# Second expert layer of a two-layer adaLN model: three phases over 48 tiles, or six groups of eight tiles with up and down parts interleaved

## The chip, the cores and the metric

One core of one Trainium2 chip runs the whole program. The metric is the device time of one execution in microseconds (us), the median of several runs. Engines: PE is TensorE (PEld its weight loads), DVE VectorE, ACT ScalarE, POOL GpSimd, SP SyncE.

## The reference, cut to what matters

The model has 2 x 1024 tokens of width 128 and two layers, each with a mixer over time and a mixture of experts behind it. The change lies in the second mixture: 16 experts of hidden width 256, two for each token.

```python
scores = einsum('btd,nd->btn', x, router_w) + router_bias
topv, topi = top_k(scores, 2)
weights = softmax(topv)
mag  = einsum('td,ndh->tnh', fx, bank_mag)
freq = einsum('td,ndh->tnh', fx, bank_freq)
hidden  = tanh(mag) * cos(softplus(freq) + 0.1 + bank_phase)
out_all = einsum('tnh,nhd->tnd', hidden, bank_down)
out = sum over the two chosen experts of out_all * weights
out = out * rsqrt(mean(out * out) + 1e-6) * norm_w
```

Everything is float32. The kernel computes only the chosen experts: the 4096 pairs of a token and an expert are sorted by expert and padded to 48 tiles of 128 rows, so that a tile has one expert.

## The kernel before, in words

`adaln_two_layers` is written out by hand, one block for each engine; an engine executes its list in the written order, and semaphores tie the lists together. PSUM has eight banks of 128 x 512 floats.

The second expert layer runs in three phases over the 48 tiles (ST1 = 48; a pair is two tiles, a group GT = 4 tiles).

Up phase. POOL gathers a tile's 128 rows from HBM (`take_rows`, L469) into a ring of eight slots (xl1). PE transposes a pair (`turn_pair`, L1477), ACT copies it to SBUF (`copy_xt1`, L966), and PE multiplies it with the two experts' weights (`up_pair`: freq L1485, mag L1490). Ahead of each product PE reads the tile's expert number from SBUF into a register. ACT takes |freq| of a pair from PSUM (`freq_abs`, L971) and copies mag (`mag_copy`, L976). DVE adds the phase to max(freq, 0), tile by tile (`take_up`, L2012, which also reads the expert's number). Softplus is max(x, 0) + ln(1 + exp(-|x|)): ACT does `soft_exp` (L980) and `soft_log` (L984) on a group, DVE adds it (`argument`, L2021), finds the whole turns (`whole_turns`, L2028) and takes them off (`part_turns`, L2034). The phase runs as a hardware loop (`Fori`) on PE, ACT and DVE; freq and mag of all 48 tiles stay in SBUF.

Sine phase. ACT loads the table set of tanh and sine once (L1018) and does both in place for twelve groups (`trig`, L1015 and L1016). SP's load of the 2 MB of down weights (down_s, L444) waits until the last tile has been taken up, since down_s lies over the space of phase_s and of weights that are used up by then.

Down phase. DVE multiplies tanh and sine of a group (`hidden`, L2065), PE transposes the product of a pair (`turn_h1`, L1510), DVE copies it to SBUF (`copy_ht`, L2070), PE multiplies (`down_pair`, L1521, into bank 6 or 7 by turns), DVE copies the result into a ring of eight (`copy_y`, L2078), and POOL scatters each tile's rows to HBM (`put_rows`, L475). The loops run on PE and DVE. When every put has landed, SP loads the rows back in token order (y1, L437), and DVE and ACT mix the two experts, normalise and store.

Of the kernel before, what the change touches and what calls it, by code (L numbers as in the profile page):

```python
# [12 lines left out]
P = 128  # L13
# [22 lines left out]
XR = 8  # L36
# [4 lines left out]
NG = ST1 // GT  # L41
# [15 lines left out]
SCORE = (SQ1, XT1)  # L57
W0, W1 = 3, 4
# [23 lines left out]
def adaln_two_layers(nc, x, consts, vecs, w_in, conv_rows, w_x, w_dt, w_out, w1, b1, w2, b2, wmod,  # L82
# [9 lines left out]
    with ctx:  # L92
# [96 lines left out]
        freq, e = place("freq", [P, ST1, H1], at=f0_at)  # L189
# [44 lines left out]
        down_s, e = place("down_s", [P, E1, FK1, C], at=w_end - E1 * H1 * 4)  # L234
        assert e <= w_end
# [4 lines left out]
        y0_at = e  # L240
        y0 = [None, None]
# [20 lines left out]
        mag, e = place("mag", [P, ST1, H1], at=w_end)  # L262

        xl1, e = place("xl1", [P, XR, C], at=h_at)
        xt1, e = place("xt1", [P, 2, 2 * P], at=e)
        assert e <= hT_at
        ys1, e = place("ys1", [P, XR, C], at=h_at)
        ht1, e = place("ht1", [P, 2, 2 * H1], at=e)
        assert e <= hT_at
        fabs, e = place("fabs", [P, 2, GT, H1], at=hT_at)  # L270
# [73 lines left out]
        def _(sp):  # L344
# [108 lines left out]
        def _(pool):  # L453
# [137 lines left out]
            for j in range(ST1):  # L591
                take_rows(1, j, xl1, XR)
            for j in range(ST1):
                put_rows(1, j, ys1, j // 2)

        @block.scalar
        def _(act):
# [362 lines left out]
            act.sem_inc(S["theta1"], 2)  # L960
            act.sem_inc(S["mag_sb1"], 2)

            def copy_xt1(p, u):

                act.wait_ge(S["xt_ps1"], p * 2 + 4)
                nc.scalar.activation(xt1[:, u, :], ps[:, u, 0:2 * P], ACT.Copy).then_inc(S["xt_sb1"], 1)  # L966

            def freq_abs(p, u, q):

                act.wait_ge(S["freq_ps1"], p + 1)  # L970
                nc.scalar.activation(fabs[:, q, 2 * u:2 * u + 2, :].rearrange("p a h -> p (a h)"), bank(2 + 2 * u), ACT.Abs).then_inc(S["up_abs1"], 1)  # L971

            def mag_copy(p, u):

                act.wait_ge(S["mag_ps1"], p + 1)
                nc.scalar.activation(mag[:, bass.ds(p * 2, 2), :].rearrange("p a h -> p (a h)"), bank(3 + 2 * u), ACT.Copy).then_inc(S["mag_sb1"], 1)  # L976

            def soft_exp(g, q):
                act.wait_ge(S["up_abs1"], g * 2 + 2)
                nc.scalar.activation(fabs[:, q, :, :], fabs[:, q, :, :], ACT.Exp, scale=-2 * PI).then_inc(S["soft_e1"], 1)  # L980

            def soft_log(g, q):
                act.wait_ge(S["soft_e1"], g + 1)
                nc.scalar.activation(fabs[:, q, :, :], fabs[:, q, :, :], ACT.Ln, bias=1.0).then_inc(S["soft_l1"], 1)  # L984

            def up_group(g, q, g1=None, last=False):

                act.wait_ge(S["theta1"], g + 1)
                freq_abs(g * 2, 0, q)
                if not last:  # L990
                    copy_xt1(g * 2 + 2, 0)
                if g1 is not None:
                    soft_exp(g1, 1 - q)
                mag_copy(g * 2, 0)
                if g1 is not None:
                    soft_log(g1, 1 - q)
                freq_abs(g * 2 + 1, 1, q)
                if not last:
                    copy_xt1(g * 2 + 3, 1)
                mag_copy(g * 2 + 1, 1)  # L1000

            copy_xt1(0, 0)
            copy_xt1(1, 1)
            up_group(0, 0)
            with act.Fori(0, NG // 2 - 1) as i:
                for q in range(2):
                    up_group(i * 2 + (q + 1), 1 - q, g1=i * 2 + q)
            up_group(NG - 1, 1, g1=NG - 2, last=True)
            soft_exp(NG - 1, 1)
            soft_log(NG - 1, 1)  # L1010

            def trig(g):

                gs = bass.ds(g * GT, GT)
                nc.scalar.activation(mag[:, gs, :], mag[:, gs, :], ACT.Tanh)  # L1015
                nc.scalar.activation(freq[:, gs, :], freq[:, gs, :], ACT.Sin, scale=-TURN).then_inc(S["trig1"], 1)  # L1016

            act.preload_act_table_set(SILU_TANH_SIN)  # L1018
            act.wait_ge(S["mag_sb1"], 2 + 2 * NG)
            act.wait_ge(S["turned1"], NG - 1)  # L1020
            with act.Fori(0, NG - 1) as g:
                trig(g)
            act.wait_ge(S["turned1"], NG)
            trig(NG - 1)
# [19 lines left out]
            act.preload_act_table_set(LOG_EXP)  # L1044
# [8 lines left out]
        def _(pe):  # L1053
# [419 lines left out]
            def turn_pair(i, j):  # L1473

                for t in (j, j + 1):
                    pe.wait_ge(loaded[t % XR], i * 16 + 16 * (rounds(1, t % XR) + t // XR + 1))
                    nc.tensor.transpose(ps[:, j // 2 % 2, t % 2 * P:(t % 2 + 1) * P], xl1[:, t % XR, :], ident).then_inc(S["xt_ps1"], 1)  # L1477
# [22 lines left out]
            for p in range((ST1 - XR) // 2, ST1 // 2):  # L1500
                up_pair(p, p % 2)
                if p + 2 < ST1 // 2:
                    turn_pair(0, 2 * p + 4)
# [675 lines left out]
```

## Time and profile before

| | us |
|---|---|
| three runs | 721.39, 735.26, 736.58 |
| median | 735.26 |
| the profiled execution | 722.88 |
| its span | 721.0 |

The profile is that of one execution; its times are microseconds from the start of its span. "Busy" is the time in which an engine executes. The clock column (PEclk) is the TensorE clock that was granted in a stretch, as a share of full speed. The chain of waits is the work that ended last, followed back step by step: at each step to what released it, or to the instruction ahead of it on its engine. "Issue" is time in which an engine waited for nothing that the profile shows. "Another core or an unknown queue" is what is left where no releaser was found; only one core runs here.

### The profile page before, as it was taken

Reading aid. Unit: us, or ns where it says so; the run is one execution under the profiler, and the core shown is the slowest. Engines: PE = TensorE matmul, PEld = TensorE weight load, DVE = VectorE, ACT = ScalarE, POOL = GpSimd, SP = SyncE. Lnnn points to the kernel's source line nnn. Section 1 sums busy time; section 2 is a strip of 40 time slices with the busy share of each in tenths; the row PEclk is TensorE's granted clock in tenths of the full one; section 3 lists DMA queues with packets and bytes.
Section 4 is the critical chain, followed back from the end, with each engine's and each line's share of the span. In section 5 each row is a group of like instructions: output and inputs, shape, how many; then the busy total and the mean of one; then the engine's idle time right before and its main releaser. Section 6 shows DMA issues by size and latency. Waiting matters only on the chain.

```text
span 721.0 us, 9280 instructions
## 1 busy us (share of the span) xinstructions
PE 548.3 (76%) x2190; PEld 335.3 (46%) x2191; DVE 465.2 (65%) x847; ACT 339.6 (47%) x680; POOL 424.1 (59%) x324
## 2 busy tenths in 40 slices
PE   7689799989988999757576794778977777577820
PEld 3233234334433435447566791346535555466610
DVE  5777988998897997614522344456814777745517
ACT  3757636845763552222122235746416777950005
POOL 3477999988997892166465544300076771276750
PEclk8989989989988899878899888989877999787865
DMA  6323444333233220246456654000211121311125
GB/s 181 135 97 108 135 132 164 98 107 121 94 128 103 88 59 16 76 114 182 155 180 172 187 167 128 0 1 1 59 48 36 44 37 11 128 40 40 47 72 141
DMA packets 45438, 69.06 MB, mean 96 GB/s; under 512 B 6162, under 2 KB 25460, under 8 KB 45268
## 3 DMA queue, kind: packets, MB, share of 16 engines
q1 hardware_dynamic: 39828, 57.17, 25.7%
q0 software_dynamic: 5568, 11.41, 6.1%
q8 instruction: 17, 0.28, 0.2%
q14 instruction: 25, 0.20, 0.1%
HBM read 59.45 MB, written 9.11 MB: 95 GB/s over the span
## 4 chain that ended last, share of the span: by engine, by line
PE 49%; DVE 13%; issue 11%; ACT 9%; another core or an unknown queue 6%; DMA 5%; POOL 4%; DVEq 2%; ACTq 1%; SPq 1%; POOLq 0%
PE ps L1180 12%; PE ps L1325 5%; PE ps L1336 4%; PE ps L1143 4%; DVE hs L1820 4%; PE ps L1174 4%; PE ps L1521 3%; PE ps L1376 2%; POOL y_dram L475 2%; PE ps L1485 2%; PE ps L1510 2%; PE ps L1087 2%; DVE prod L1830 1%; ACT ps L709 1%
## 5 line engine op out<-in xcount | busy, mean ns | idle before, releaser
L521 POOL TENSOR_TENSOR bu<-uT,b_sb 128x1024 f32<-128x1024 f32 x62 | 145.9, 2375 | 1.9 <-DMA b_sb<-b_rows 1.7
L475 POOL DMA_INDIRECT y_dram<-ys,rows_i x87 | 89.7, 1031 | 95.3 <-DVE ys L1903 39.6
L1180 PE MATMUL ps<-prod,cst 128*128 128x512 f32 x256 | 130.2, 654 | 3.2 <-DVE yT L1840 3.2
L469 POOL DMA_INDIRECT xl<-h_dram,rows_i x87 | 90.4, 1039 | 68.9 <-DVE rows_i L1704 36.1
L709 ACT ACTIVATE ps<-dtT,neg_a 128x512 f32<-128x512 f32 x128 | 85.3, 684 | 54.3 <-DVE hs L1820 53.4
L532 POOL TENSOR_TENSOR prod<-hs,c_sb 128x1024 f32<-128x1024 f32 x32 | 76.6, 2395 | 23.5 <-PE ps L1180 14.9
L1180 PEld LDWEIGHTS ps<-prod,cst 128*128 128x128 f32 x256 | 50.3, 207 | 82.7 <-issue 77.9
L1820 DVE TENSOR_TENSOR_SCAN hs<-ps,carry,bu 128x512 f32<-128x512 f32 x64 | 77.5, 1262 | 4.5 <-ACT ps L709 4.5
L1820 DVE TENSOR_TENSOR_SCAN hs<-ps,bu 128x512 f32<-128x512 f32 x64 | 73.9, 1203 | 7.2 <-ACT ps L709 7.0
L1336 PE MATMUL ps<-w_s,ht 128*128 x312 | 50.8, 315 | 32.9 <-ACT ht L842 16.6
L842 ACT ACTIVATE ht<-ps,b1T 128x128 f32<-128x128 f32 x78 | 24.6, 364 | 90.5 <-PE ps L1325 44.5
L1336 PEld LDWEIGHTS ps<-w_s,ht 128*128 128x128 f32 x312 | 45.2, 223 | 37.1 <-issue 37.1
L1893 DVE TENSOR_SCALAR ht<-ps,b1T 128x128 f32<-128x128 f32 x78 | 23.8, 346 | 57.7 <-remote 26.5
L1174 PE MATMUL ps<-bc_f,sel_f 32*128 32x512 f32 x64 | 40.6, 717 | 20.1 <-DVE prod L1830 13.9
L1521 PE MATMUL ps<-down_s,ht 128*128 x192 | 39.5, 350 | 17.6 <-issue 8.9
L1325 PE MATMUL ps<-xt,w1r 128*128 128x128 f32 x312 | 47.1, 301 | 0.8 <-issue 0.8
L1485 PE MATMUL ps<-mf_s,xt 128*128 x96 | 31.1, 451 | 21.1 <-issue 18.2
L1325 PEld LDWEIGHTS ps<-xt,w1r 128*128 128x128 f32 x312 | 44.0, 218 | 1.1 <-issue 1.1
L1521 PEld LDWEIGHTS ps<-down_s,ht 128*128 128x128 f32 x192 | 32.2, 241 | 25.3 <-issue 24.6
L2012 DVE SCALAR_TENSOR_TENSOR freq<-ps,phase_s 128x256 f32 (+1 forms) x48 | 20.3, 423 | 35.4 <-ACT fabs L971 19.7
L1094 PE MATMUL ps<-ones_b 128*128 128x512 bf16 x104 | 33.9, 476 | 11.3 <-DMA y0b<-y_dram 7.2
L1830 DVE TENSOR_TENSOR prod<-hs,ps 128x1024 f32<-128x1024 f32 x32 | 38.3, 1196 | 4.2 <-PE ps L1174 2.9
(293 smaller groups left out, 935.4 us busy)
## 6 DMA issues: line engine op xcount, KB each, us to landing
b_sb<-b_rows SPq DMA_DIRECT2D x31, 512.0 KB
w1r<-in_w SPq DMA_DIRECT2D x39, 256.0 KB
c_sb<-b_rows SPq DMA_DIRECT2D x32, 256.0 KB, 3.7
mf_s<-in_mf SPq DMA_DIRECT2D x16, 256.0 KB
w_s<-in_w SPq DMA_DIRECT2D x9, 256.0 KB, 4.0
h_dram<-h_tok SPq DMA_DIRECT2D x8, 256.0 KB
phase_s<-in_phase SPq DMA_DIRECT2D x16, 128.0 KB
down_s<-in_down SPq DMA_DIRECT2D x1, 2048.0 KB, 7.3
```

The lines of the kernel that those rows point to most:

```text
L469: pool.indirect_dma_start(xl[:, j % slots, :], None, h_dram[l], bass.IndirectOffsetOnAxis(ap=rows_i[:, 0, j:j + 1], axis=0)).then_inc(load ...
L475: pool.indirect_dma_start(y_dram[l], bass.IndirectOffsetOnAxis(ap=rows_i[:, 1, j:j + 1], axis=0), ys[:, j % XR, :], None).then_inc(saved[j ...
L521: nc.gpsimd.tensor_tensor(bu[:, g % RING, :, :], uT[:, c % 2, :, :], b_sb[:, k % BRING, g % 2, :].unsqueeze(1).broadcast_to([P, ND, CHUNK] ...
L532: nc.gpsimd.tensor_tensor(prod[:, g % RING, :, :], hs[:, g % RING, :, :], c_sb[:, k % CRING, :].unsqueeze(1).broadcast_to([P, ND, CHUNK]), ...
L709: nc.scalar.activation(decay_of(g, d), dtT[:, c % 2, d, :], ACT.Exp, scale=neg_a[:, d, n:n + 1]).then_inc(S["a_ready"], 1)
L1174: nc.tensor.matmul(bank(C_BANK), sel_f[:, n // 2, :], bc_f[:, c % 2, :], start=True, stop=True).then_inc(S["row_ps"], 1)
L1180: last = nc.tensor.matmul(bank(Y_BANK + d), ident, prod[:, g % RING, d, :], start=n == 0, stop=n == NS - 1)
L1325: last = nc.tensor.matmul(ps[:, b, at:at + P], w1r[:, j % WR, k * P:(k + 1) * P], xt0[:, j % 2, :], start=True, stop=True)
L1336: last = nc.tensor.matmul(ps[:, 6 + j % 2, 0:C], ht0[:, j % 2, k * P:(k + 1) * P], w2_s[:, bass.ds(e, 1), k, :].rearrange("p a c -> p (a c ...
L1485: last = nc.tensor.matmul(ps[:, 2 + 2 * u, t * H1:(t + 1) * H1], xt1[:, u, t * P:(t + 1) * P], mf_s[:, bass.ds(e[t], 1), H1:2 * H1].rearra ...
L1521: last = nc.tensor.matmul(ps[:, 6 + u, t * C:(t + 1) * C], ht1[:, u, (t * FK1 + k) * P:(t * FK1 + k + 1) * P], down_s[:, bass.ds(e, 1), k, ...
L1820: nc.vector.tensor_tensor_scan(hs[:, g % RING, d, :], decay_of(g, d), bu[:, g % RING, d, :], carry[:, d, n:n + 1] if c % 2 else 0.0, ALU.m ...
```

## The change

The layer now goes through six groups of eight tiles (GS = 8, NGS = 6) and seven stages, all written out without loops. Stage g holds the up part of group g and the sine and down part of group g - 1. The rings of freq, |freq| and mag hold two groups. The parts that change with it:

- PE: transposes four tiles at a time (`turn_rows`) into the one bank TURN1; two banks each for freq and mag; HT1 in banks 5 and 6; down has the single bank 7.
- ACT: `mag_tanh` takes tanh straight from PSUM, in place of the copy and the tanh in place; the table set is switched twice in each stage, tanh and sine ahead of a stage's pairs, log and exp behind them.
- POOL: 24 takes ahead, then a put and a take by turns, then the last 24 puts.
- SP: down_s has a place of its own and is loaded once the first layer's rows are read back (some 80 us ahead of the first take); PE waits for it once at the layer's start.

On DVE, in the up phase's loop before, the steps of three groups (the g of take_up, g - 1 of argument, g - 2 of the two turns) stand between each other. `freq<-ps,phase_s` is take_up, `route<-freq` whole_turns, `freq<-route,freq` part_turns, `freq<-fabs,freq` argument:

```order
L2028 TENSOR_SCALAR route<-freq 128x1024
L1886 ISA
L1886 TENSOR_LOAD tile_i
L1886 ISA x2
L2012 ISA
L2012 REGISTER_ALU
L2012 SCALAR_TENSOR_TENSOR freq<-ps,phase_s 128x256
L2033 REGISTER_ALU
L2034 SCALAR_TENSOR_TENSOR freq<-route,freq 128x1024
L2020 ISA
L2021 SCALAR_TENSOR_TENSOR freq<-fabs,freq 128x1024
```

A single half group passes in each turn, with a take_up between two of its steps. In a stage after, at the end of one stage and the start of the next (ht and ys are copy_ht and copy_y; the line numbers are those of the changed kernel):

```order
L2051 TENSOR_TENSOR hd_170<-mag,freq 128x1024
L2056 COPY ht_167<-ps 128x512 x2
L2065 COPY ys_169<-ps 128x256 x2
L2034 SCALAR_TENSOR_TENSOR freq<-fabs,freq 128x1024 x2
L2040 TENSOR_SCALAR route<-freq 128x1024 x2
L2045 SCALAR_TENSOR_TENSOR freq<-route,freq 128x1024 x2
L1898 TENSOR_LOAD tile_i
L1898 ISA x2
L2026 ISA
L2026 SCALAR_TENSOR_TENSOR freq<-ps,phase_s 128x256
```

The two arguments of a group now stand behind the last two copies of y of the group ahead, and all six steps of the sine stand ahead of the stage's first take_up.

On PE, in the down phase's loop before, each pair's down product (`ps<-down_s,ht`) stands between the transposes of hidden (`ps<-cst,hd`) of its neighbours:

```order
L1521 MATMUL ps<-down_s,ht_168 128x128
L1521 ISA
L1521 MATMUL ps<-down_s,ht_168 128x128
L1507 REGISTER_ALU
L1510 MATMUL ps<-cst,hd_170 128x128 x4
L1516 REGISTER_ALU
L1309 ISA
L1309 TENSOR_LOAD tile_i
L1309 ISA x2
L1521 ISA
L1521 MATMUL ps<-down_s,ht_168 128x128
```

In a stage after, the transposes of four gathered tiles (`ps<-cst,xl`), of two pairs of hidden, and then the third up pair (`ps<-mf_s,xt`, L1488 freq and L1494 mag):

```order
L1478 MATMUL ps<-cst,xl_168 128x128 x4
L1508 MATMUL ps<-cst,hd_170 128x128 x8
L1308 TENSOR_LOAD tile_i
L1308 ISA x2
L1308 TENSOR_LOAD tile_i
L1308 ISA x2
L1488 ISA
L1488 MATMUL ps<-mf_s,xt_166 128x256
L1488 ISA
L1488 MATMUL ps<-mf_s,xt_166 128x256
L1494 ISA
L1494 MATMUL ps<-mf_s,xt_166 128x256
```

The up pair has moved between the transposes of hidden and the first down product, which comes next in the list.

On ACT, at the end of a stage after and the start of the next, where before the loop had no table load at all:

```order
L985 ACTIVATE fabs<-ps 128x512
L993 ACTIVATE mag<-ps 128x512
L998 ACTIVATE freq<-freq 128x1024
L1022 ACT_TABLE_LOAD
L1004 ACTIVATE fabs<-fabs 128x1024 x2
L1007 ACTIVATE fabs<-fabs 128x1024 x2
L1012 ACT_TABLE_LOAD
L985 ACTIVATE fabs<-ps 128x512
L993 ACTIVATE mag<-ps 128x512
```

The exponentials and logarithms of both half groups (L1004, L1007) have moved between two table loads, behind the sine (L998).

The diff, cut:

```diff
-        freq, e = place("freq", [P, ST1, H1], at=f0_at)
+        freq, e = place("freq", [P, 2, GS, H1], at=f0_at)
+        fabs, e = place("fabs", [P, 2, GS, H1], at=e)
+        mag, e = place("mag", [P, 2, GS, H1], at=e)
...
-        down_s, e = place("down_s", [P, E1, FK1, C], at=w_end - E1 * H1 * 4)
-        assert e <= w_end
+        down_s, e = place("down_s", [P, E1, FK1, C], at=w_end)
...
+            sp.dma_start(down_s[:, :, :, :], down).then_inc(S["in_down"], 16)
             for c in range(NCHUNK):
                 save_rows(1, c)
-            sp.wait_ge(S["up_sb1"], ST1 + GT)
-            sp.dma_start(down_s[:, :, :, :], down).then_inc(S["in_down"], 16)
...
-            for j in range(ST1):
+            for j in range(AHEAD1):
                 take_rows(1, j, xl1, XR)
             for j in range(ST1):
                 put_rows(1, j, ys1, j // 2)
+                if j + AHEAD1 < ST1:
+                    take_rows(1, j + AHEAD1, xl1, XR)
...
+                nc.scalar.activation(pair_of(mag, p), bank(MAG1 + p % 2), ACT.Tanh).then_inc(S["mag_sb1"], 1)
...
+            for g in range(NGS + 1):
+                act.preload_act_table_set(SILU_TANH_SIN)
+                for i in range(GS // 2):
+                    p = g * (GS // 2) + i
+                    if g < NGS:
+                        freq_abs(p)
+                        mag_tanh(p)
+                        if p % 2 == 0 and 2 <= p < ST1 // 2 - 2:
+                            copy_xt1(p // 2 + 1)
+                    if g and i % 2:
+                        sines(2 * (g - 1) + i // 2)
+                act.preload_act_table_set(LOG_EXP)
+                if g < NGS:
+                    soft_logs(g)
...
+                if p:
+                    pe.wait_ge(S["dn_sb1"], p + 2)
...
+                        last = nc.tensor.matmul(ps[:, DOWN1, t * C:(t + 1) * C], ht1[:, p % 2, (t * FK1 + k) * P:(t * FK1 + k + 1) * P],
...
+            turn_rows(0)
+            turn_rows(1)
+            for g in range(NGS + 1):
+                u, d = g * (GS // 2), (g - 1) * (GS // 2)
+                if g < NGS:
+                    up_pair(u)
+                    up_pair(u + 1)
+                if g:
+                    turn_h1(d)
+                    turn_h1(d + 1)
+                if g < NGS:
+                    up_pair(u + 2)
+                if g:
+                    down_pair(d)
+                if g < NGS:
+                    up_pair(u + 3)
+                if g:
+                    down_pair(d + 1)
+                    turn_h1(d + 2)
+                    turn_h1(d + 3)
+                    down_pair(d + 2)
+                    down_pair(d + 3)
...
+            for g in range(NGS + 1):
+                u, d, k = g * (GS // 2), (g - 1) * (GS // 2), 2 * (g - 1)
+                if g:
+                    argument(k)
+                    argument(k + 1)
+                    whole_turns(k)
+                    whole_turns(k + 1)
+                    part_turns(k)
+                    part_turns(k + 1)
+                if g < NGS:
+                    take_up(u)
+                    take_up(u + 1)
+                if g:
+                    hidden(k)
+                    copy_ht(d)
+                    copy_ht(d + 1)
+                if g < NGS:
+                    take_up(u + 2)
+                if g:
+                    copy_y(d)
+                if g < NGS:
+                    take_up(u + 3)
+                if g:
+                    copy_y(d + 1)
+                    hidden(k + 1)
+                    copy_ht(d + 2)
+                    copy_ht(d + 3)
+                    copy_y(d + 2)
+                    copy_y(d + 3)
```

The wait on `dn_sb1` lets `down_pair(p)` into the one down bank only when `copy_y(p - 1)` has emptied it; `turn_rows` of the next group stands behind every second `up_pair`, inside it.

## Rows read from the trace of the kernel before

**Rows 1.** Windows: start:end, length, busy of each engine, PEclk, DMA share, GB/s.

```profile
555.00:616.00 61.00, 42.12 (x176) 32.71 (x176) 44.26 (x68) 45.74 (x77) 31.46 (x27) 0.94 0.21 33
616.00:623.00 7.00, 2.23 (x8) 1.43 (x8) 5.72 (x7) 6.99 (x8) 0.00 (x0) 0.51 0.63 264
...
636.00:680.00 44.00, 34.43 (x180) 29.57 (x181) 25.02 (x39) 4.88 (x5) 32.10 (x29) 0.77 0.12 42
```

**Rows 2.** Chain of waits, the layer's start: start, length, what.

```profile
523.17 1.10 POOL xl L469
...
525.82 0.94 POOL xl L469
...
527.06 2.30 DMA xl<-h_dram,rows_i
```

**Rows 3.** Chain of waits, the up loop.

```profile
557.90 1.66 issue
559.55 1.13 PE ps L1485 x4
560.68 0.86 PE ps L1490 x4
...
572.24 1.14 PE ps L1485 x4
```

**Rows 4.** Chain of waits, between the phases.

```profile
614.33 7.34 DMA down_s<-in_down
```

**Rows 5.** Chain of waits, the down loop and the layer's end.

```profile
638.00 2.24 PE ps L1521 x8
...
649.91 0.89 issue
650.80 2.24 PE ps L1521 x8
...
673.63 0.71 PE ps L1521 x4
...
674.66 0.71 PE ps L1521 x4
675.36 0.44 PE ps L1510 x4
...
696.11 2.23 DMA y_dram<-ys,rows_i
...
699.69 0.36 SPq L437
```

**Rows 6.** Instruction groups of DVE, 523 to 698: busy, mean ns | idle before.

```profile
L2012 DVE SCALAR_TENSOR_TENSOR freq<-ps,phase_s 128x256 f32 x40 | 16.9, 423 | 15.4 <-issue 10.9 <-ACT fabs L971 4.2
L2070 DVE COPY ht<-ps 128x512 f32<-128x512 f32 x24 | 16.5, 687 | 6.4 <-PE ps L1510 5.5 <-remote 0.9
...
L2021 DVE SCALAR_TENSOR_TENSOR freq<-fabs,freq 128x1024 f32 x10 | 12.2, 1222 | 4.4 <-ACT fabs L984 2.6 <-issue 1.7
...
L2078 DVE COPY ys<-ps 128x256 f32<-128x256 f32 x24 | 10.1, 422 | 30.5 <-remote 13.7 <-PE ps L1521 12.3 <-issue 4.3
L2065 DVE TENSOR_TENSOR hd<-mag,freq 128x1024 f32 x8 | 9.8, 1220 | 0.4
...
L2028 DVE TENSOR_SCALAR route<-freq 128x1024 f32 x10 | 6.8, 683 | 0.0
```

**Rows 7.** Instruction groups of ACT, the same stretch.

```profile
L971 ACT ACTIVATE fabs<-ps 128x512 f32<-128x512 f32 x24 | 14.3, 597 | 13.5 <-issue 8.4 <-PE ps L1485 4.2 <-DVE freq L2021 0.7
L984 ACT ACTIVATE fabs<-fabs 128x1024 f32<-128x1024 f32 x12 | 12.7, 1060 | 0.0
...
L1018 ACT ACT_TABLE_LOAD x1 | 1.3, 1283 | 0.0
```

**Rows 8.** Chain of waits, shares by line: 300 to 434, then 515 to 721.

```profile
by line: PE ps L1325 25.0%; PE ps L1336 23.8%; another core or an unknown queue 23.7%; issue 12.2%; ACT ht L842 3.5%; ACTq L839 2.7%; DMA xl<-h_dram,rows_i 2.3%; PE ps L1314 2.1%; PE ps L1087 1.3%; POOL xl L469 0.9%; POOL y_dram L475 0.7%; 
...
by line: issue 20.1%; PE ps L1521 12.0%; PE ps L1485 6.6%; POOL y_dram L475 6.1%; PE ps L1510 6.1%; another core or an unknown queue 5.9%; PE ps L1490 3.8%; DMA down_s<-in_down 3.6%; DVEq L1886 3.0%; PE ps L1087 2.8%; DMA y1b<-y_dram 2.7%; 
```

More of the change, by code:

```diff
@@ L973, in mag_copy @@
-            def mag_copy(p, u):
-                act.wait_ge(S["mag_ps1"], p + 1)
[L976 to L1016, printed above, removed]
@@ new lines, in mag_tanh, with sines @@
+            def mag_tanh(p):
+                g = p // (GS // 2)
+                act.wait_ge(S["mag_ps1"], p + 1)
+                if g >= 2:
+                    act.wait_ge(S["hid1"], 2 * (g - 1))
+                nc.scalar.activation(pair_of(mag, p), bank(MAG1 + p % 2), ACT.Tanh).then_inc(S["mag_sb1"], 1)
+            def sines(k):
+                act.wait_ge(S["turned1"], k + 1)
+                nc.scalar.activation(both(freq, k), both(freq, k), ACT.Sin, scale=-TURN).then_inc(S["trig1"], 1)
@@ new lines, in soft_logs @@
+            def soft_logs(g):
+                for k in (2 * g, 2 * g + 1):
+                    act.wait_ge(S["up_abs1"], 2 * k + 2)
+                    nc.scalar.activation(both(fabs, k), both(fabs, k), ACT.Exp, scale=-2 * PI).then_inc(S["soft_e1"], 1)
+                for k in (2 * g, 2 * g + 1):
+                    act.wait_ge(S["soft_e1"], k + 1)
+                    nc.scalar.activation(both(fabs, k), both(fabs, k), ACT.Ln, bias=1.0).then_inc(S["soft_l1"], 1)
+            copy_xt1(0)
+            copy_xt1(1)
@@ L2050, in _ @@
-            take_group(0, 0)
-            take_group(1, 1, g1=0)
-            with dve.Fori(0, NG // 2 - 1) as i:
-                for q in range(2):
-                    take_group(i * 2 + (q + 2), q, g1=i * 2 + (q + 1), g2=i * 2 + q)
-            whole_turns(NG - 2, 0)
-            part_turns(NG - 2, 0)
-            argument(NG - 1, 1)
-            whole_turns(NG - 1, 1)
-            part_turns(NG - 1, 1)
-            def hidden(g, q):
-                gs = bass.ds(g * GT, GT)
-                dve.wait_ge(S["trig1"], g + 1)
-                nc.vector.tensor_tensor(hd1[:, q, :, :], mag[:, gs, :], freq[:, gs, :], ALU.mult).then_inc(S["hid1"], 1)
@@ new lines, in argument, with whole_turns @@
+            def argument(k):
+                dve.wait_ge(S["soft_l1"], k + 1)
+                dve.wait_ge(S["up_sb1"], GT * (k + 1))
+                nc.vector.scalar_tensor_tensor(out=both(freq, k), in0=both(fabs, k), scalar=1.0 / (2 * PI), in1=both(freq, k),
+                                               op0=ALU.mult, op1=ALU.add).then_inc(S["theta1"], 1)
+            def whole_turns(k):
+                dve.wait_ge(S["theta1"], k + 1)
+                nc.vector.tensor_scalar(hold[:, k % 2, :, :], both(freq, k), MAGIC, None, ALU.add).then_inc(S["whole1"], 1)
@@ new lines, in part_turns, with hidden @@
+            def part_turns(k):
+                dve.wait_ge(S["whole1"], k + 1)
+                nc.vector.scalar_tensor_tensor(out=both(freq, k), in0=hold[:, k % 2, :, :], scalar=-MAGIC, in1=both(freq, k),
+                                               op0=ALU.add, op1=ALU.subtract).then_inc(S["turned1"], 1)
+            def hidden(k):
+                dve.wait_ge(S["trig1"], k + 1)
+                nc.vector.tensor_tensor(hd1[:, k % 2, :, :], both(mag, k), both(freq, k), ALU.mult).then_inc(S["hid1"], 1)
@@ L2080, in down_steps @@
-            def down_steps(p, g, stored, last=False):
-                for h in range(XR // 2):
-                    if h % 2 == 0 and not (last and h):
-                        hidden(g + (h // 2 + 1), 1 - h // 2)
-                    if not (last and h == XR // 2 - 1):
-                        copy_ht(p + (h + 1), (h + 1) % 2)
-                    copy_y(p + h, h, stored)
-            hidden(0, 0)
-            copy_ht(0, 0)
-            down_steps(0, 0, None)
-            with dve.Fori(0, ST1 // XR - 2) as i:
-                down_steps(i * (XR // 2) + XR // 2, i * 2 + 2, i + 1)
```

165 lines of the change are left out of this document (66 added, 99 removed).

## The prediction

> **What bounds the kernel now.** I read the windows over the second expert layer first, then its chain of waits, then the instruction groups of VectorE and ScalarE. The layer runs from the first take at 523.17 [rows 2] to SP's load of y1 at 699.69 [rows 5], 176.5 us, and no engine fills it. In the up phase (555 to 616) PE is busy 42 us of 61, DVE 44 and ACT 46; in the down phase (636 to 680) PE 34 us of 44, POOL 32, DVE 25 and ACT nearly nothing [rows 1]. The granted clock differs too: 0.94 of full speed in the up phase, 0.77 in the down phase [rows 1], where each round of the loop starts with eight matmuls that take 2.24 us [rows 5].
>
> Eight tiles take 12.69 us in the up loop (559.55 to 572.24 [rows 3]) and 12.80 us in the down loop (638.00 to 650.80 [rows 5]): 25.5 us for both. Between the phases nothing useful happens on PE for most of 7 us: the window 616 to 623 holds 2.23 us of PE work at a clock of 0.51 [rows 1], while down_s needs 7.34 us to land after its issue at 614.33 [rows 4]. In both loops the chain hops between PE, ACT and DVE: a DVE step ends, PE spends 1.66 us on reading two expert numbers, then multiplies [rows 3]; in the down loop that is 0.89 us for one [rows 5].
>
> **The change, part by part.** The bubble between the phases goes, worth at most the 7.34 us of down_s [rows 4]: that load now stands ahead of the layer, and it has the whole second mixer's time to land. What remains is whether a stage, the up part of eight tiles and the down part of eight others in one list, is shorter than the 25.5 us that both cost apart. The places are the same, the waits differ, so I walk once through a stage in the new order. DVE is the engine that never gets free to run ahead; s = 0 is its first argument, and all durations are from [rows 6] unless named.
>
> 1. argument x2, whole_turns x2, part_turns x2: part_turns is the same operation on the same shape as argument, so 2 x (1.22 + 0.68 + 1.22) = 6.24. Four take_up at 0.42: 7.9. hidden(k) 1.22: 9.15. All that time PE has only the two up pairs of the stage, done before, and stands for about 4 us.
> 2. PE turns the two pairs of hd1 (0.44 each [rows 5]): 10.0. up_pair(u+2) follows, freq 0.86 and mag 0.86 [rows 3]: 11.75; down_pair(d) some 1.2 (eight matmuls, 2.24 at the low clock [rows 5], half of it at the high): 13.0; copy_y 0.42: 13.4.
> 3. up_pair(u+3) 1.72 and four turns of rows 0.44: 15.1. down_pair(d+1) 1.2: 16.4; copy_y(d+1): 16.8. The Abs of the same pair (0.60 [rows 7]) and its take_up lie beside this.
> 4. hidden(k+1), behind copy_y(d+1) in DVE's list, 1.22: 18.0. Turn 0.44, copy_ht 0.69: 19.15. Expert read 0.89, two tiles of down from 673.63 to 675.37 = 1.74 [rows 5]: 21.8. copy_y 0.42: 22.2. There is one down bank now, so down_pair(d+3) waits for that copy: 0.89 + 1.74 + 0.42 = 3.05, stage end at 25.2.
>
> So a stage at the high clock costs P = 25.2 us, against 25.5 of the two loops: the interleave fills the engines' idle time with the same length of chain, since hidden, turn, copy and down of two half groups follow each other in one list, and the second bank that overlapped two down pairs is gone.
>
> ScalarE now changes its table twice in a stage, 12 loads more than the 2 of before. One costs 1.28 us [rows 7]. Its work in a stage, by the rows' means, is four Abs and four Tanh of 0.60, two Sin, two Exp and two Ln of 1.06, two copies of at most 0.6 and two loads: about 15 us; it ends some 4 us ahead of the next argument, so I cost the loads at nothing. If that cover were gone, all 12 would cost 15 us. The Trainium skill, "ScalarE: Activation LUTs", section "What ACT_TABLE_LOAD costs", speaks against this change: a switch of set costs the load and a drain of similar length, about 2.66 us, and work is to be grouped by set. The trace agrees on the load. By the page's figure a stage would hold 5.3 us of switches, an estimate, which the same slack still covers to within a microsecond or two; the sum stays.
>
> POOL has eight takes and eight puts in a stage. Takes start 1.24 us apart (the take at 525.82 and the next one, whose transfer the chain enters at 527.06 [rows 2]); with a put like a take that is 20 us, under P. PE's list, DVE's and ACT's lose the loops' branches and counters; the code becomes long instead. What that does is bounded by rows of the two ways of writing in this kernel: in the stretch 515 to 721 the chain puts 5.9% (12 us of 206) to "another core or an unknown queue", in the first expert layer, which is unrolled, 23.7% of 134 us, or 32 [rows 8]. I take nothing for it on either side, as the walk holds none of the 12 us that the loops pay; the ends are 12 us of gain in the walk's own comparison (already in it) and about 30 us of loss. The Trainium skill, "Runtime: NRT & Kernel Launch", section "Instruction fetch mechanics", has it the other way: straight code is fetched ahead, a taken branch can stall, and unrolling is preferred; by that the sum would stay at the walk. The rows speak against it as far as they go, since the stops are larger where the code is straight, but they don't name a cause.
>
> The clock is the term I can't read off. The PE work on the chain of a stage is 0.88 + 1.72 + 1.2 + 2.16 + 1.2 + 0.44 and about 1.4 in the two last pairs, 9.0 us, which doubles at the low clock: P is between 25.2 and 34.2. The stage mixes the two phases, with the long stand of point 1 added, so I take the mean of 0.94 and 0.77 [rows 1]: 0.86, which is the low level in 28% of the time, 2.5 us. P = 27.7.
>
> The start: group 0 has to fill first, and its first up pair stands behind the turn of tile 7. Take 2 starts at 525.82, take 7 five times 1.24 later, at 532.0, and lands 2.30 after that [rows 2], 534.3; turning, copying and reading bring up(0) to about 536.4. Four pairs, two at 1.72, two at twice that for the low clock, and 1.1 for reading experts between them: 11.4. Then Abs, Tanh, a table load, two Exp, one Ln, 5.7 us [rows 7]: the first argument at 553 (549 at the high clock, 557 at the low). The last stage has no up part: the same walk without it ends at 23.4, with 2.8 of low clock for its share of 0.77, and the last put's issue, landing and SP's wake need 3.9 us more (3.6 of it from 696.11 to 699.69 [rows 5]): together 30.1. Sum: 553 + 5 x 27.7 + 30.1 = 721.6 against 699.7, +22 us. Against the profiled execution, 722.88, that gives 744.8. The runs shown have a median of 735.26, so that execution is at their lower end; I forecast 747, two above the sum.
>
> **The rivals.** All in the same sum; at P = 23.9, without low clock in the last stage, nothing changes.
>
> *The parts overlap (faster).* DVE's list is less of a chain than I walk, PE works ahead in every stand, and the stage falls to POOL's 20 us: 553 + 100 + 27.3 = 680, -19 us, 704. For it: PE, DVE and ACT are each busy under 75% of either phase [rows 1], and ACT idles in the whole down phase. Against: DVE executes in its written order, and hidden(k+1) stands behind copy_y(d+1). It decides from P under 21.
>
> *The clock stays up (no change).* P = 25.2 and a high clock at the end: 553 + 126 + 27.3 = 706.3, +7 us, 730. For it: 0.94 in the up loop with similar gaps of 1 to 2 us [rows 1, 3]. Against: 0.77 where PE is busier.
>
> *The unrolled list stops (much slower).* PE halts some 3 us and more in each stage as in the first expert layer: 30 us on top of the 22, 775. For it: rows 8. Against: that layer also streams weights, which this one doesn't. It decides from one stop per stage of over 3 us.
>
> *The change doesn't do what it says:* the ring waits (rings of two groups, puts 24 tiles behind takes) run the stages one after the other, without overlap; then a stage costs the walk plus the two up pairs ahead of it, 3.4 us, P = 31: 738.1 at the end, +38, 761. For it nothing in the rows; it goes into the upper end.
>
> **How the numbers follow.** The forecast, +13 to +30 (P of 26.5 to 29.3), has 0.40; overlap 0.20; the clock staying up 0.24; stops and no overlap together 0.16. About 2%, 14.5 us, is what a measurement can tell from no change. Faster is the overlap case: 0.20. The same is the high clock and the lower edge of the forecast, 0.30; slower is the rest, 0.50. Cases of both signs hold most of the chance; the forecast's own range is 736 to 756, and the one that should hold 8 times in 10 reaches from the overlap at 705 to just above the stops, 782.
>
> **What would show it.** In the changed profile: the spacing of the pairs of argument on DVE gives P directly (27.7; 25.2 with a granted clock near 1; 20 if POOL is packed). PE should idle about 4 us ahead of the first turn of hd1 in each stage, with "DVE hd" as its releaser; DVE should wait for PE ahead of each of the two last copies of y; ACT should end its Ln ahead of the argument that takes it, with table loads of 1.28 us. The gap between the phases should be gone and down_s should land long ahead. I am wrong if ACT ends last, if PE's stops are put to an unknown queue, or if P is under 24.

## The result and the profile after

The changed kernel takes 757.7 us (median of ten runs, 748.0 to 766.6), the kernel before 724.25 (ten runs): the ratio is 1.042, 95% interval 1.036 to 1.048. It is slower, by 33 us in the medians and by 30 us in the ratio. The medians take all runs, the ratios of this document only those of the faster of two states that the runs fall into, and the profiles shown of the change, e5, e6 and e10 are of slower ones.

The profiled execution took 763.36 us, near the upper end of the ten, 40.5 more than that of before. The layer itself, from the first take at 530.71 to the first of SP's loads of y1 at 741.02, took 210.3 against 176.5, 33.8 more. The first take is 7.5 us later than before, which is no effect of the change's order: with the same code ahead of the layer it lay between 519 and 533 in the runs below.

The windows over the changed layer, cut at the first argument of each stage on DVE (fill, five full stages, the last stage without an up part), answer to [rows 1]:

```profile
530.71:561.91 31.20, 22.53 (x76) 13.53 (x74) 3.66 (x10) 11.79 (x17) 21.64 (x23) 0.78 0.18 47
561.91:590.99 29.08, 17.09 (x77) 14.32 (x78) 15.41 (x24) 16.08 (x20) 12.54 (x13) 0.72 0.10 28
590.99:625.77 34.78, 22.33 (x92) 18.01 (x90) 15.68 (x26) 14.11 (x18) 18.47 (x17) 0.70 0.12 33
625.77:655.74 29.97, 17.89 (x82) 13.63 (x80) 15.58 (x25) 13.88 (x18) 15.67 (x14) 0.78 0.16 31
655.74:683.96 28.22, 19.61 (x88) 16.05 (x88) 15.53 (x25) 14.11 (x18) 14.14 (x13) 0.80 0.15 31
683.96:711.54 27.58, 19.27 (x80) 15.68 (x80) 15.39 (x25) 13.51 (x17) 9.67 (x8) 0.75 0.06 20
711.54:741.43 29.89, 12.37 (x48) 10.41 (x48) 12.96 (x18) 3.40 (x3) 11.61 (x10) 0.50 0.07 23
```

The full stages take 29.1, 34.8, 30.0, 28.2 and 27.6 us, the fill 31.2, the last 29.5 (the window above ends with the second of SP's loads, at 741.43). The granted clock is 0.70 to 0.80 in the full stages, under the 0.94 of the up loop [rows 1], and 0.50, all at the low level, in the last. No engine is busy for more than 70% of a full stage. Both halves of the old layer cost 25.5 us a group of eight tiles; the bubble of [rows 4] is gone.

Two of the full stages show the list undisturbed, the fourth and the fifth. In the fourth (the timeline; start, length, engine, line, tiles, and in brackets the idle time before and what ended it):

```profile
655.74 2.35 DVE L2034 SCALAR_TENSOR_TENSOR freq<-fabs,freq 128x1024 f32<-128x1024 f32 x2
...
659.21 2.35 DVE L2045 SCALAR_TENSOR_TENSOR freq<-route,freq 128x1024 f32<-128x1024 f32 x2
...
664.16 1.26 DVE L2051 TENSOR_TENSOR hd<-mag,freq 128x1024 f32<-128x1024 f32 x1 [0.99 <-ACT freq L998]
...
665.48 1.09 PE L1508 MATMUL ps<-cst,hd 128*128 128x128 f32 x8 [3.32 <-issue]
...
667.12 2.07 PE L1488 MATMUL ps<-mf_s,xt 128*128 x4 [0.55 <-issue]
...
668.98 1.78 PE L1494 MATMUL ps<-mf_s,xt 128*128 x4
...
671.49 1.03 PE L1488 MATMUL ps<-mf_s,xt 128*128 x4
671.69 0.42 DVE L2065 COPY ys<-ps 128x256 f32<-128x256 f32 x1 [0.53 <-PE ps L1520]
...
674.75 0.42 DVE L2065 COPY ys<-ps 128x256 f32<-128x256 f32 x1 [0.26 <-issue]
...
675.09 1.21 DVE L2051 TENSOR_TENSOR hd<-mag,freq 128x1024 f32<-128x1024 f32 x1
...
676.27 2.00 ACT L1004 ACTIVATE fabs<-fabs 128x1024 f32<-128x1024 f32 x2
...
678.18 1.99 ACT L1007 ACTIVATE fabs<-fabs 128x1024 f32<-128x1024 f32 x2
...
680.16 0.42 DVE L2065 COPY ys<-ps 128x256 f32<-128x256 f32 x1 [1.82 <-PE ps L1520]
...
681.48 2.10 PE L1520 MATMUL ps<-down_s,ht 128*128 x8 [1.35 <-DVE ys L2065]
...
683.62 0.42 DVE L2065 COPY ys<-ps 128x256 f32<-128x256 f32 x1 [3.03 <-PE ps L1520]
```

The six steps of the sine and the take-ups bring the end of the first hidden to 665.42, 9.7 us after the stage's start. PE has waited 3.3 us for it; its third up pair then runs at the low clock (0.54 granted there), 3.6 us from 667.12 to 670.76, where the fourth pair at 671.49 takes 1.03 for its freq half. The first copy of y ends at 672.1 and the second at 675.2, and only then comes the second hidden. From there the chain is hidden, turn, copy, down, copy, down, copy. The Ln of the next group ends at 680.2, 3.8 us ahead of the argument at 683.96 that needs it.

In the chain of waits, the stages before that hold something else, called stops below:

```profile
539.61 2.43 DMA xl<-h_dram,rows_i
...
594.92 2.18 another core or an unknown queue
...
619.46 10.24 another core or an unknown queue
629.75 2.88 another core or an unknown queue
...
738.71 2.23 DMA y_dram<-ys,rows_i
741.43 0.50 SPq L439
```

2.18 us early in the second full stage, 10.24 from 619.46 across its end and 2.88 behind that in the third, 15.3 together (two smaller ones, 1.10 and 0.69, follow the first), with the same releaser as in [rows 8]: none that the profile knows. In the groups, PE's idle time ahead of the transposes of hidden and the table loads answer to [rows 6, 7]:

```profile
L1508 PE MATMUL ps<-cst,hd 128*128 128x128 f32 x96 | 17.5, 341 | 32.4 <-DVE hd L2051 24.1 <-issue 8.3
...
L1012 ACT ACT_TABLE_LOAD x7 | 9.0, 1283 | 0.1
L1022 ACT ACT_TABLE_LOAD x7 | 9.0, 1283 | 0.1
```

### The profile page after: what moved, and what is told of

Its sections match the earlier page's. It is cut to its first block, busy times and chain, and to the rows that moved or that the text cites. A ratio compares the mean times of both kernels' runs of the same rounds, so it can differ in the third digit from the quotient of the medians.

```text
span 761.6 us, 8856 instructions
## 1 busy us (share of the span) xinstructions
PE 563.6 (74%) x2190; PEld 343.3 (45%) x2190; DVE 469.2 (62%) x846; ACT 344.5 (45%) x668; POOL 422.4 (55%) x324
## 4 chain that ended last, share of the span: by engine, by line
PE 50%; DVE 16%; issue 11%; ACT 9%; another core or an unknown queue 7%; DMA 3%; POOL 2%; DVEq 1%; ACTq 1%; SPq 1%; POOLq 0%
PE ps L1179 11%; DVE hs L1832 5%; PE ps L1142 4%; PE ps L1324 4%; PE ps L1335 4%; PE ps L1520 4%; PE ps L1488 3%; PE ps L1173 3%; PE ps L1494 2%; PE ps L1375 2%; PE ps L1508 2%; DVE prod L1842 1%; PE ps L1086 1%; ACT ps L712 1%
## 5 line engine op out<-in xcount | busy, mean ns | idle before, releaser
L476 POOL DMA_INDIRECT y_dram<-ys,rows_i x87 | 92.3, 1061 | 131.6 <-DVE ys L2065 76.9
L470 POOL DMA_INDIRECT xl<-h_dram,rows_i x87 | 87.4, 1004 | 67.2 <-DVE rows_i L1716 38.4
L1335 PE MATMUL ps<-w_s,ht 128*128 x312 | 48.8, 306 | 33.6 <-ACT ht L845 17.6
L845 ACT ACTIVATE ht<-ps,b1T 128x128 f32<-128x128 f32 x78 | 24.6, 364 | 88.5 <-remote 42.5
L1335 PEld LDWEIGHTS ps<-w_s,ht 128*128 128x128 f32 x312 | 43.5, 216 | 38.0 <-issue 37.9
L1173 PE MATMUL ps<-bc_f,sel_f 32*128 32x512 f32 x64 | 39.0, 691 | 19.8 <-DVE prod L1842 16.0
L1520 PE MATMUL ps<-down_s,ht 128*128 x192 | 39.5, 366 | 16.8 <-DVE ys L2065 8.2
L2026 DVE SCALAR_TENSOR_TENSOR freq<-ps,phase_s 128x256 f32<-128x256 f32 x48 | 19.4, 421 | 49.2 <-issue 25.9
L1093 PE MATMUL ps<-ones_b 128*128 128x512 bf16 x104 | 37.2, 513 | 11.9 <-DMA y0b<-y_dram 7.1
L1520 PEld LDWEIGHTS ps<-down_s,ht 128*128 128x128 f32 x192 | 35.0, 261 | 21.9 <-issue 21.1
L985 ACT ACTIVATE fabs<-ps 128x512 f32<-128x512 f32 x24 | 14.3, 598 | 64.1 <-PE ps L1488 46.8
L1508 PE MATMUL ps<-cst,hd 128*128 128x128 f32 x96 | 17.5, 341 | 32.4 <-DVE hd L2051 24.1
```

The lines of the kernel that those rows point to most:

```text
L470: pool.indirect_dma_start(xl[:, j % slots, :], None, h_dram[l], bass.IndirectOffsetOnAxis(ap=rows_i[:, 0, j:j + 1], axis=0)).then_inc(load ...
L476: pool.indirect_dma_start(y_dram[l], bass.IndirectOffsetOnAxis(ap=rows_i[:, 1, j:j + 1], axis=0), ys[:, j % XR, :], None).then_inc(saved[j ...
L1093: nc.tensor.matmul(bank(b).rearrange("p (a c) -> p a c", c=P), ones_b[:, :], ones_b[:, :].unsqueeze(1).broadcast_to([P, CT, P]), start=Tru ...
L1173: nc.tensor.matmul(bank(C_BANK), sel_f[:, n // 2, :], bc_f[:, c % 2, :], start=True, stop=True).then_inc(S["row_ps"], 1)
L1335: last = nc.tensor.matmul(ps[:, 6 + j % 2, 0:C], ht0[:, j % 2, k * P:(k + 1) * P], w2_s[:, bass.ds(e, 1), k, :].rearrange("p a c -> p (a c ...
L1520: last = nc.tensor.matmul(ps[:, DOWN1, t * C:(t + 1) * C], ht1[:, p % 2, (t * FK1 + k) * P:(t * FK1 + k + 1) * P], down_s[:, bass.ds(e, 1) ...
```

## The experiments

Each kernel was timed beside the kernel before; a stage's length is the distance of the first arguments on DVE in its profile. "Undisturbed" are the full stages without a stop of several us in the chain.

| run | us, median | ratio to before, 95% interval | full stages, us |
|---|---|---|---|
| the change | 757.7 | 1.042 (1.036 to 1.048) | 29.1 34.8 30.0 28.2 27.6 |
| e1 one table set | 752.1 | 1.037 (1.021 to 1.052) | 26.3 28.6 31.7 29.8 28.5 |
| e2 two down banks | 746.0 | 1.031 (1.017 to 1.045) | 28.1 32.0 27.2 26.3 27.0 |
| e3 second hidden ahead | 750.4 | 1.041 (1.029 to 1.053) | 27.3 34.3 31.4 28.1 25.1 |
| e4 idle matmuls | 744.6 | 1.030 (1.020 to 1.040) | 28.8 29.1 29.1 27.9 27.7 |
| e5 no gather, no scatter | 733.0 | 1.013 (1.006 to 1.021) | 26.5 27.0 27.0 27.7 27.0 |
| e6 before, no loops | 720.2 | 0.989 (0.984 to 0.994) | |
| e7 = e2 + e3 | 739.9 | 1.024 (1.016 to 1.032) | 31.0 31.1 28.7 22.5 21.4 |
| e8 = e7 + idle matmuls | 727.7 | 1.009 (1.005 to 1.014) | 26.2 31.1 28.1 22.6 21.9 |
| e9 no gather | 737.9 | 1.022 (1.015 to 1.028) | 26.8 27.1 27.4 27.1 27.6 |
| e10 no scatter | 745.3 | 1.029 (1.020 to 1.038) | 27.1 27.8 27.5 27.8 27.0 |
| e11 = e6, no gather, no scatter | 679.3 | 0.942 (0.938 to 0.945) | |
| e12 = e8, no gather, no scatter | 700.6 | 0.967 (0.959 to 0.975) | 21.7 22.2 21.8 21.9 21.7 |

**e1, one table set.**

```diff
+            act.preload_act_table_set(SILU_TANH_SIN)
             for g in range(NGS + 1):
-                act.preload_act_table_set(SILU_TANH_SIN)
...
-                nc.scalar.activation(both(fabs, k), both(fabs, k), ACT.Exp, scale=-2 * PI).then_inc(S["soft_e1"], 1)
+                nc.scalar.activation(both(fabs, k), both(fabs, k), ACT.Tanh, scale=-2 * PI).then_inc(S["soft_e1"], 1)
```

> The changed kernel with one table set through the whole layer: the Exp and Ln of softplus are left out and a Tanh on the same data stands in their place, so 12 of the 14 loads of 1.28 us are gone and ScalarE's work is otherwise as long. Theory (a stage is the chain of DVE's list and PE, ScalarE ends some 4 us ahead): undisturbed stages stay at 27.6 to 28.3 us, the time at 748 to 762. Rival (the switches stand on the path, at 1.3 or at 2.7 us each): stages of 25.0 to 25.6 or of 22.5 us, 15 to 30 us less in all, about 727 to 742.

Measured: 752.1, and the intervals of e1 and of the change overlap. The full stages without a stop of over 1 us take 26.3, 28.6, 29.8 and 28.5 us, those of the change 29.1, 28.2 and 27.6. Twelve loads fewer bought nothing that can be measured; they stood beside the chain.

**e2, two banks for down.**

```diff
-TURN1, FREQ1, MAG1, HT1, DOWN1 = 0, 1, 3, 5, 7
+TURN1, FREQ1, MAG1, HT1, DOWN1 = 0, 1, 3, 5, (7, 4)
...
-                if p:
-                    pe.wait_ge(S["dn_sb1"], p + 2)
+                if p >= 2:
+                    pe.wait_ge(S["dn_sb1"], p + 1)
```

> The changed kernel with two banks for down, by turns; the second is taken from mag, which keeps one. Theory: the last down pair no longer waits for the copy of the one ahead of it; 0.9 of reading an expert and 0.4 of copy leave the chain, 1.3 to 1.8 us a stage, 8 to 11 us over six stages, and the one mag bank costs under 0.5 a stage: stages of about 26.5 us, 745 to 750. Rival (PE's clock or POOL sets the stage): no change, 752 to 762; if the mag bank is the tighter one, slower than 760.

Measured: 746.0, undisturbed stages of 26.3 to 27.2 us and a last stage of 27.2 instead of 29.5: some 1 to 2.3 us a stage, as the chain has it. The intervals of the times overlap.

**e3, the second hidden ahead.**

```diff
-                    if g and i % 2:
-                        sines(2 * (g - 1) + i // 2)
+                    if g and i == 1:
+                        sines(2 * (g - 1))
+                        sines(2 * (g - 1) + 1)
...
                     copy_ht(d + 1)
+                    hidden(k + 1)
                 if g < NGS:
                     take_up(u + 2)
                 if g:
                     copy_y(d)
+                    copy_ht(d + 2)
...
                     copy_y(d + 1)
-                    hidden(k + 1)
-                    copy_ht(d + 2)
```

> The changed kernel with the second sine and the second hidden of a stage moved ahead: ACT does both sines behind the second pair, DVE does both hidden steps ahead of the third take_up, and the transposes and copies of the third and fourth pair stand behind the first and second down pair. Theory (the order of DVE's list makes the chain: hidden(k+1) waits behind copy_y(d+1)): hidden 1.2, turn 0.4 and copy_ht 0.7 with their waits leave the end of the chain, 3 to 5 us a stage, stages of 23 to 25 us, 725 to 738. Rival (the clock sets the length, whatever the order): the stage keeps within 1 us of 28, 750 to 760.

Measured: 750.4, a miss in the time. The one undisturbed full stage, the fifth, takes 25.1 us, and the last 26.6 instead of 29.5: 2.5 to 2.9 us, so the order counts. The stages two to four, 34.3, 31.4 and 28.1, are as long as they were. Where the gain went in them is not shown: the stops in this chain add up to 9.6 us, fewer than the change's 17.1.

**e4, idle matmuls in PE's waits.**

```diff
                 if g:
+                    spin(HT1, 8)
                     turn_h1(d)
...
                     down_pair(d + 1)
+                    spin(HT1, 3)
                     turn_h1(d + 2)
```

> The changed kernel with idle matmuls on PE: eight ahead of the first transposes of hidden in a stage and three ahead of the third, into the bank that these transposes write next; they fall into waits that PE has anyway. Theory (the low clock after PE's stand of 3 to 4 us costs 2 to 3 us a stage): granted clock above 0.9 in the stages, P of 25 to 26 us, 735 to 748. Rival (the clock does not count, the chain is waits): no change, 752 to 762; if the matmuls outlast the waits, slower.

Measured: 744.6, but not in the way that the theory has it. The undisturbed stages stay at 27.9 and 27.7 us with a granted clock of 0.81. The time saved lies in the second and third full stages (29.1 each), whose stops were shorter in this profile. What the clock costs was not settled by this run.

**e5, no gathers and no scatters.**

```diff
+                if l:
+                    pool.dma_start(xl[:, j % slots, :], h_dram[l][j % 16 * P + 1:(j % 16 + 1) * P + 1, :]).then_inc(loaded[u], 16)
...
+                if l:
+                    pool.dma_start(y_dram[l][j * P:(j + 1) * P, :], ys[:, j % XR, :]).then_inc(saved[j % XR], 16)
```

> The changed kernel with the second layer's gathers and scatters left out: POOL issues in their place plain transfers of 128 rows in order, as many and as large, with the same semaphores. Theory (the chain and the clock set the stage; POOL's 20 us lie beside it): undisturbed stages stay at 27 to 28.5 us. On the stops of several us that the chain puts to an unknown queue in the first three stages, where gathers and scatters run together: if the indirect transfers make them, they are gone and the layer is 8 to 15 us shorter, 738 to 748; if they come from PE or its clock, they stay, 748 to 760.

Measured: 733.0, under both expectations. Its windows (fill, the second, third and fifth full stage):

```profile
532.74:553.84 21.10, 18.21 (x76) 11.96 (x74) 3.65 (x11) 12.01 (x17) 12.83 (x24) 0.93 0.28 75
...
580.35:607.38 27.03, 18.86 (x88) 15.54 (x88) 15.41 (x26) 14.00 (x18) 9.46 (x17) 0.82 0.14 42
607.38:634.33 26.95, 19.14 (x88) 15.68 (x88) 15.37 (x26) 14.00 (x18) 8.51 (x16) 0.82 0.13 40
...
662.05:689.06 27.01, 18.50 (x80) 14.86 (x80) 15.31 (x25) 13.51 (x17) 4.27 (x8) 0.82 0.06 20
```

POOL is busy 9 us of 27 where it was busy 18 of 35, no stop is left in the layer's chain, and all five full stages lie between 26.5 and 27.7 us. The three stages that took 93.8 now take 80.5, and the fill 21.1 instead of 31.2; some 5 of these 10 us are POOL's own, since its eighth take goes out 3.9 us after the first instead of 8.9. So the stops hang on the indirect transfers, and 27 us is what the list costs.

**e6, the kernel before without its loops.**

```diff
-            with pe.Fori(0, ST1 // XR - 1) as i:
+            for i in range(ST1 // XR - 1):
```

> The kernel before with its six hardware loops of the second expert layer written out; order and waits as before. Theory (the list's order and the clock made the change slower, not the writing out): within 8 us of the kernel before, 716 to 732, rather faster, since the 1.66 us from a wait to the first product holds loop registers. Rival (long code stops PE as it does in the first expert layer, or fetches of instructions stall): 20 to 30 us slower, 742 to 755, with stops of 3 us and more in the chain.

Measured: 720.2, ratio 0.989: a little faster than before, and the fastest of the kernels here that compute the whole model. Written-out code alone does not make the stops: they add up to 13.1 us in this chain and to 12.1 in that of before, and e5, written out as well, has none. The Trainium skill, "Runtime: NRT & Kernel Launch", section "Instruction fetch mechanics", prefers unrolling to taken branches; the time agrees, though no run tells whether fetches or loop registers gave the 1.1%. Its windows (up, the bubble, down):

```profile
565.00:617.00 52.00, 36.65 (x166) 28.64 (x166) 40.86 (x66) 42.11 (x72) 32.10 (x26) 1.00 0.25 34
617.00:625.00 8.00, 1.67 (x7) 1.27 (x8) 6.69 (x8) 7.97 (x9) 0.00 (x0) 0.57 0.71 262
625.00:702.00 77.00, 50.34 (x283) 41.10 (x281) 37.19 (x59) 18.36 (x20) 52.42 (x48) 0.79 0.12 42
```

**e7 and e8, the two edits together, and idle matmuls with them.**

> The changed kernel with both the two down banks and the second sine and hidden moved ahead. Theory (both shorten one chain): more together than apart, since the copies of y no longer hold the list; undisturbed stages of 22 to 24 us, 728 to 740. Rival (PE at the low clock is the floor: 20 us of PE work a stage): stages of 25 to 26 us, 740 to 750.

> The last one with eight idle matmuls ahead of each stage's first transposes of hidden. Theory: the clock is up for the third up pair and the down pairs, another 1 to 3 us a stage, stages of 21 to 23 us, 720 to 733, about the kernel before. Rival (the clock falls whatever PE does in the wait, or the idle matmuls only lengthen PE's list): no better than without them, 730 to 750.

Measured: 739.9 and 727.7. The undisturbed stages are 22.5 and 21.4, and 22.6 and 21.9 us, 6 us less than the change's; the first three, in which gathers still run beside scatters, keep 26 to 31. e8 lies in the range of its theory, but not by its mechanism: the undisturbed stages are no shorter than in e7. In the profiles its layer is 4.9 us shorter, all of it in the first full stage (26.2 instead of 31.0), and what is left of the 12 us between the medians stands in no stage. A stop in e8, in the second of them (timeline, PE's down pairs, POOL and DVE's copies of y):

```profile
598.54 1.06 PE L1521 MATMUL ps<-down_s,ht 128*128 x8
...
600.65 0.99 POOL L476 DMA_INDIRECT y_dram<-ys,rows_i  x1 [0.30 <-issue]
...
601.33 0.71 PE L1521 MATMUL ps<-down_s,ht 128*128 x4 [1.74 <-DVE ht L2058]
601.95 0.97 POOL L470 DMA_INDIRECT xl<-h_dram,rows_i  x1 [0.30 <-issue]
...
602.23 0.71 PE L1521 MATMUL ps<-down_s,ht 128*128 x4 [0.19 <-issue]
...
603.23 0.99 POOL L476 DMA_INDIRECT y_dram<-ys,rows_i  x1 [0.30 <-issue]
...
604.52 0.97 POOL L470 DMA_INDIRECT xl<-h_dram,rows_i  x1 [0.30 <-issue]
...
605.58 0.42 DVE L2067 COPY ys<-ps 128x256 f32<-128x256 f32 x1 [5.02 <-remote]
...
610.58 0.42 DVE L2067 COPY ys<-ps 128x256 f32<-128x256 f32 x1 [4.58 <-remote]
```

PE's records of a down pair stand at 598.54 and of the next at 601.33; their ends in a profile are modelled. DVE's copies of the two start at 605.58 and 610.58, 6.0 and 7.6 us after those ends; the trace has PE's raising of the semaphore that they wait for at 605.55 and 610.55. All that time POOL issued a scatter or a gather every 1.29 us, with one gap of 0.8, in which it waited for the first of these copies.

**e9 and e10, only the gathers or only the scatters left out.**

> The changed kernel with only the gathers left out: plain transfers of 128 rows in order in their place, the scatters as they are. Theory (the stops come where gathers and scatters follow each other without a gap on POOL): no stop of over 3 us, stages of 26 to 28 us throughout, 733 to 740, of which the fill gives 10 us. Rival (the scatters alone make them): stops stay in the first three stages, 745 to 752.

> The changed kernel with only the scatters left out: plain transfers of 128 rows in their place, the gathers as they are. The fill of 31 us stays. Theory (gathers and scatters without a gap make the stops): stages of 26 to 28 us, 740 to 748. Rival (the gathers alone make them): stops stay where gathers run, the first three stages, 748 to 758.

Measured: 737.9 and 745.3; no stop in the full stages of either, and all ten between 26.8 and 27.8 us. In this list, where a stage has eight of each, neither kind alone makes the stops. It isn't the mixture that makes them, though. The fill has gathers alone, and there e10 has one: a product of PE ends at 549.10, and ACT's Abs of it starts at 552.88, while POOL issues takes every 1.25 us up to 550.47. The kernel before never has both kinds at once in this layer, and its chain shows two stops beside gathers and two beside scatters:

```profile
538.65 4.42 another core or an unknown queue
...
595.35 2.24 another core or an unknown queue
...
631.24 3.65 another core or an unknown queue
...
658.62 1.74 another core or an unknown queue
```

POOL issues one transfer behind the other there, every 1.25 to 1.8 us, and 16 in a stage of 28 us bring it back to that. So what the stops seem to need is indirect transfers close upon each other, of whatever kind; no run varies their distance alone.

**e11 and e12, the kernel before and e8 without gathers and scatters.**

> The kernel before, loops written out, with gathers and scatters left out and plain transfers in their place, as e5 did for the changed kernel. Theory (besides the stops, the change costs by the order of its stage): 13 to 20 us under e6, some 700 to 707, so that the distance to e5 stays at 25 us or more. Rival (all that the change costs is stops): both come out alike, 725 to 733.

> The kernel of e8 (two down banks, second sine and hidden ahead, idle matmuls) with gathers and scatters left out and plain transfers in their place. Theory (its first three stages of 26 to 31 us are stops, its last full ones of 22 show its list): 21.5 to 23 us in every stage, 700 to 708, at or under e11. Rival (the first stages are longer for another reason): they stay over 25 us, 712 to 722.

Measured: 679.3 and 700.6. e12's stages are as expected, 21.7 to 22.2 us each, but it is not at or under e11, as its theory had it. Three of its windows:

```profile
566.25:588.41 22.16, 18.52 (x96) 14.55 (x96) 15.58 (x26) 14.23 (x19) 9.22 (x17) 0.92 0.17 51
588.41:610.22 21.81, 17.80 (x96) 14.15 (x96) 15.44 (x26) 13.92 (x19) 8.41 (x16) 0.92 0.16 47
...
632.11:653.85 21.74, 17.73 (x91) 13.80 (x92) 15.32 (x26) 13.02 (x18) 4.27 (x8) 0.92 0.08 28
```

e11 is far under what both theories said. By the ratios the old order lost 34 us to its indirect transfers (e6 less e11, 4.7%), the changed one 21 (the change less e5, 2.9%); in the profiles 8 and 10 of them lie in the fill. Without them the old order takes 10.6 us a group in its up phase (argument starts at 540.17 and, eight half groups on, at 582.68) and 9.4 in its down phase (hidden at 602.59 and, nine on, at 644.92), 20.0 together, at a granted clock near 1 in both phases:

```profile
550.00:590.00 40.00, 30.59 (x146) 24.67 (x144) 34.31 (x54) 35.60 (x61) 10.89 (x18) 1.00 0.12 32
...
600.00:656.39 56.39, 41.73 (x275) 33.14 (x274) 34.83 (x57) 16.26 (x17) 25.62 (x48) 0.98 0.17 57
```

## Why the prediction came out as it did

**The sum.** 747 us were forecast and 757.7 measured, just above the forecast's own range of 736 to 756 and inside the wide one. The layer is 11.9 us longer than its sum: 1.4 in the fill, 11.1 in the full stages, of which 10.7 lie in the first three, and 0.6 less in the last.

**The stage.** P = 27.7 was the forecast; undisturbed it is 27.6 and 28.2, and 26.5 to 27.8 in the fifteen full stages of e5, e9 and e10. The walk through DVE's list gave 9.15 for the end of the first hidden (9.7 measured), then 13.4 for the first copy of y (16.4), 16.8 for the second (19.4), 18.0 for the second hidden (20.6), 22.2 (24.8) and 25.2 (28.3) for the last copies. The distance of 2.5 to 3 us arises between the first hidden and the first copy, where the up pair took 3.6 us at the low clock instead of 1.72, and stays. That is the size of the clock term, 2.5, but in part by luck: the term took a clock of 0.86, where 0.80 and 0.75 were granted in these two stages, and by its own rule that gives stages of 28.8 and 29.7. e4 did not confirm that keeping PE busy takes the term back. The order as the cause is shown by e2 and e3, singly 1 to 3 us a stage, together 6.

**Fill and last stage.** 29.8 us to the first argument were forecast, 31.2 measured; 30.1 for the last stage, 29.5 measured. The fill fits by luck: it holds a price of the indirect transfers that the sum had not, since without them it is 21.1 (e5), and POOL's earlier takes explain only 5 of these 10 us.

**Table loads.** Costed at nothing with 4 us of slack; 3.8 measured, and e1 shows that they cost nothing that can be seen. Against the figure of the Trainium skill ("ScalarE: Activation LUTs", section "What ACT_TABLE_LOAD costs"), about 2.66 us for a switch with its drain, the trace has the load alone: Sin at 673.91 for 1.05, load from 674.98 for 1.28, Exp at 676.27, with no drain of its length in between.

**The stops.** This is the step that missed. "I take nothing for it on either side": in the profile the chain has stops of 15.3 us in the second and third full stage, and the first three stages are 13.3 us longer than in e5. With them the sum of +22 becomes the +34 that the layer shows. One of the prediction's own signs of being wrong came true with this: stops that are put to an unknown queue. The rival that had stops in it gave them to the unrolled code, 30 us in the prediction; that cause alone is wrong, since the full stages of e5, e9 and e10 are as much written out and have none. These runs put the stops down to indirect transfers that follow each other on POOL; that the written-out code has a part in how long they last is not excluded, as no run has the new order in loops. How these hold up what PE releases, stays open: a plain transfer also halves POOL's busy time, so descriptors, packets and POOL's own work aren't told apart.

**The 25.5 us of the two loops.** They were taken as the length of two chains of hops. e11 has 20.0 for the same order, written out and with the indirect transfers away. Over the same rounds the kernel before takes 24.6 (arguments at 555.43 and 606.79, hidden at 627.82 and 680.66) and e6 23.2, so that about 1.4 went with the loops and 3.1 with the transfers: neither was chain. The comparison held, since both kernels ran with the transfers, but the reason "the same length of chain" did not: the new list is 7 us a group longer than the old two (27.0 in e5 against 20.0), and it only loses less to the transfers, 21 us against 34. How these 7 us divide between waits in the list and the clock (0.74 to 0.82 in e5, 0.98 and 1.00 in e11) no run separates; with the order mended and idle matmuls, e12 has 5 of them back, at 0.84 to 1.00.

**The other rivals.** Overlap down to POOL's 20 us: not reached even with the list mended, 21.4 to 22.6 in e7 and e8. The clock staying up: 0.70 to 0.80 was granted. Stages one after the other, 31: only with stops.

## What to carry to other kernels

Interleaving two phases in one list per engine pays only if the list doesn't turn both into one chain: walk through a stage step by step and look for a product that stands behind the copy of the one ahead of it. Here a second bank and a hidden step moved ahead took 6 us off a stage of 28. Before taking two loops' pitch as the length of their chains, run them once with the indirect transfers replaced by plain ones: what goes away is the price of those transfers, POOL's time among it, and not chain, and any new schedule must deal with it too.

## What the runs showed of the hardware

Indirect transfers on POOL cost more than POOL's time. Plain transfers of as many rows took 34 us off the old order and 21 off the new one. Where scatters and gathers came every 1.29 us, what PE released reached DVE up to 7.6 us after the modelled end of its last product; where gathers alone came every 1.25 us, it reached ACT 3.8 us after it. In the old order's down phase the granted clock was 0.79 with them (e6) and 0.98 without (e11), and from the first hidden to SP's load of y1 it took 79 us (621.87 to 701.19) and 62 (594.32 to 656.39).
